# Graph attention layer, f32, one core: four more pieces of the adjacency handled in halves, and one early turn moved behind a maximum

**Profiler page.** How to read it: one execution, slowest core, us unless ns; L and a number is a source line. 1 busy time by engine, 2 the same in 40 slices (tenths; PEclk the granted TensorE clock), 3 DMA queues, 4 the chain that set the end, 5 groups by cost and what they waited for, 6 DMA issues and landing times.

```text
span 251.0 us, 2790 instructions
## 1 busy us (share of the span) xinstructions
PE 240.3 (96%) x801; PEld 126.3 (50%) x801; DVE 234.0 (93%) x385; ACT 173.6 (69%) x253; POOL 42.9 (17%) x81
## 2 busy tenths in 40 slices
PE   7789999989999999999999999999999999999991
PEld 6444444334444444444444444444444444799991
DVE  1989999989999999999999999999999999999834
ACT  0688768889887696996996669686976559404402
POOL 1029000000000024430430003300330004300612
PEclk9999999999999999999999999999999999999999
DMA  7999999999999999999999999999999990100001
GB/s 198 299 346 347 350 348 347 348 347 347 347 347 349 345 349 348 336 359 351 347 349 363 347 348 347 347 363 347 350 347 363 347 281 3 44 0 1 24 21 45
DMA packets 70386, 71.50 MB, mean 285 GB/s; under 512 B 3009, under 2 KB 68866, under 8 KB 70370
## 3 DMA queue, kind: packets, MB, share of 16 engines
q1 hardware_dynamic: 34754, 34.74, 44.2%
q10 hardware_dynamic: 34656, 34.67, 43.9%
q0 software_dynamic: 960, 1.90, 2.4%
HBM read 69.21 MB, written 2.10 MB: 284 GB/s over the span
## 4 chain that ended last, share of the span: by engine, by line
PE 77%; DMA 14%; DVE 3%; ACT 2%; issue 1%; SPq 1%; ACTq 0%
PE psum L919 64%; PE psum L924 11%; DMA adj_in<-in_adj_dram 11%; DMA x_raw<-in_x_dram 3%; ACT mask_bytes L457 1%; PE psum L913 1%; DVE adj_in L611 1%; SPq L263 1%; ACT mask_bytes L446 1%; DVE s_j L607 0%; DVE weights L771 0%; DVE mask_bytes L617 0%; ACTq L282 0%; PE psum L900 0%; ACT q_row L428 0%
## 5 line engine op out<-in xcount | busy, mean ns | idle before, releaser
L919 PE MATMUL psum<-weights,xj 128*128 128x512 f32 x448 | 193.9, 593 | 1.5 <-DVE weights L771 1.5
L771 DVE SCALAR_TENSOR_TENSOR weights<-q_row,r_j,mask_t 128x512 f32<-128x512 f32 x256 | 172.5, 741 | 0.5
L919 PEld LDWEIGHTS psum<-weights,xj 128*128 128x128 f32 x448 | 84.5, 190 | 106.5 <-issue 82.2
L457 ACT ACTIVATE mask_bytes<-adj_in 128x4096 uint8<-128x4096 int32 x27 | 97.5, 3613 | 26.3 <-DMA adj_in<-in_adj_dram 22.6
L666 DVE STREAM_TRANSPOSE mask_t<-mask_bytes 128x1024 uint32<-128x1024 uint32 x27 | 33.4, 1236 | 1.0 <-ACT mask_bytes L457 1.0
L924 PEld LDWEIGHTS psum<-xj,weights 128*128 128x128 f32 x256 | 28.8, 192 | 0.5 <-issue 0.5
L924 PE MATMUL psum<-xj,weights 128*128 128x128 f32 x256 | 28.9, 275 | 0.0
L371 POOL TENSOR_SCALAR neg_mean<-total 128x4 f32<-128x4 f32 x7 | 2.1, 295 | 148.4 <-ACT x_raw L470 148.3
L380 POOL DMA_DIRECT2D out_dram<-x_raw x28 | 14.6, 527 | 19.7 <-ACT x_raw L484 19.6
L470 ACT ACTIVATE x_raw<-x_raw 128x128 f32<-128x128 f32 x28 | 8.2, 294 | 11.2 <-DVE x_raw L714 11.2
L451 ACT ACTIVATE mask_bytes<-adj_in 128x2048 uint8<-128x2048 int32 x6 | 11.1, 1902 | 4.4 <-DMA adj_in<-in_adj_dram 4.4
(11 more groups left out here) (68 smaller groups left out, 85.0 us busy)
## 6 DMA issues: line engine op xcount, KB each, us to landing
adj_in<-in_adj_dram SPq DMA_DIRECT2D x60, 512.0 KB, 13.9
adj_in<-in_adj_dram ACTq DMA_DIRECT2D x60, 512.0 KB, 14.0
adj_in<-in_adj_dram ACTq DMA_DIRECT2D x8, 256.0 KB, 10.6
adj_in<-in_adj_dram SPq DMA_DIRECT2D x8, 256.0 KB, 11.2
out_dram<-x_raw POOLq DMA_DIRECT2D x28, 64.0 KB, 5.3
x_raw<-in_x_dram ACTq DMA_DIRECT2D x4, 128.0 KB, 3.4
x_raw<-in_x_dram SPq DMA_DIRECT2D x4, 128.0 KB, 3.7
x_raw<-in_x_dram ACTq DMA_DIRECT2D x2, 256.0 KB, 6.1
```

The source lines that it names most:

```text
L457: nc.scalar.activation(mask_bytes[:, g % BYTE_SLOTS, :, :, :], adj_in[:, g % ADJ_SLOTS, :, :, :], ACT.Sign).then_inc(bytes_ready, 1)
L771: nc.vector.scalar_tensor_tensor(weights[:, slot_of(g * PC + j), :], q_row[:, n * BANK:(n + 1) * BANK], r_j[:, c:c + 1], mask_t[:, g % MAS ...
L919: nc.tensor.matmul(banks[SUM_BANK[n % 2]][:, :], xj[:, c, :], weights[:, slot_of(g * PC + j), :], start=(c == 0), stop=(c == CHUNKS - 1)). ...
```

**Old kernel.**

| what | us |
|---|---|
| time, median of 3 runs (lowest to highest) | 252.11 (252.03 to 252.84) |
| time of the profiled execution, and its span | 252.82, 251.0 |
| PE busy / DVE busy / ACT busy | 240.3 / 234.0 / 173.6 |
| chain that ended last: PE / DMA / DVE | 77% / 14% / 3% |
| `weigh` (L771), 256 tiles, mean | 0.741 |
| turn of a whole piece (L666), mean; start to start of the next weight | 1.236; 1.17 |
| turn of a half (L679), mean; start to start of the next weight | 0.704; 0.74 |
| conversion of a whole piece (L457) / of a half (L451), mean | 3.613 / 1.902 |
| conversion of piece 4 begins / of piece 5 begins (both waited for their transfer) | 42.51 / 48.49 |
| conversion of piece 3 begins, after 2.12 us of waiting for its transfer | 36.47 |
| granted TensorE clock, share of full speed | 0.999 |

**Task.**

```python
# x: (4096, 128) f32, adj: (4096, 4096) int32 of 0 and 1, attn: (256, 1) f32
s_i = x @ attn[:128]
s_j = x @ attn[128:]
e = leaky_relu(s_i + s_j.T, negative_slope=0.2)
e = e + where(adj > 0, 0.0, -1e9)
alpha = softmax(e, axis=1)
y = x + alpha @ x
out = (y - mean(y)) / sqrt(var(y) + 1e-5)      # over the 128 features
```

**Patch.** Pieces 5 to 8 are converted and turned in halves too, the turn of the first half of piece 4 comes after weight 7 of piece 3 instead of weight 5, and the transpose of the first rows of piece 0 is taken out of `first_quarter` and stands behind the row maximum.

```diff
@@ -52,7 +52,7 @@
     BY_DVE = 1
     SECOND_HALF_AT = 3
-    HALVED = (0, 1, 2, 3, 4)
+    HALVED = tuple(range(9))
     TURN_AT = 5
@@ -70,7 +70,7 @@
-    LATE_TURNS = (0, 1, 2)
+    LATE_TURNS = (0, 1, 2, 3)
@@ -616,6 +616,10 @@
                 part = slice(0, P)
                 nc.vector.tensor_scalar(mask_bytes[:, 0, :, ROWS_HALF[h], part], split_rows(0, h)[:, :, :, part], 0.0, None,
                                         ALU.is_gt).then_inc(half_bytes_ready, 1)
+
+            def turn_first_quarter(h):
+
+                part = slice(0, P)
                 dve.wait_ge(half_bytes_ready, h + 1)
                 src = mask_bytes[:, 0, :, ROWS_HALF[h], part].bitcast(u32)
@@ -645,6 +649,7 @@
             nc.vector.reduce_max(smax[:, 0:1], s_j[:], X).then_inc(row_max_ready, 1)
+            turn_first_quarter(0)
             dve.wait_ge(max_spread, 1)
@@ -652,6 +657,7 @@
             dve.wait_ge(adj_loaded[0], 16 * Q)
             first_quarter(1)
+            turn_first_quarter(1)
```

**Predicted.** TensorE was taken to set the end from its first block product, VectorE nearly as slow. Of 1.9 us removed most is given back, at most 0.9 stays: 252.1 - 0.9 = 251.2 us, range 250.6 to 252.1.

**Effect.** The kernel needs nearly the same time, 0.33% less.

The changed kernel takes 251.51 us (median of 17 runs, 250.86 to 252.66) against 252.11 us for the kernel before, timed in turn with it (17 runs, 251.57 to 253.49). The ratio is 0.9967, 95% interval 0.9955 to 0.9980: faster by 0.33%, or 0.8 us, give or take 0.3. It is not the quotient of the two medians, which is 0.9976 and lies inside the interval. Timed again on another occasion it was 251.32 against 252.26 us, ratio 0.9965 (0.9949 to 0.9980). The profiled execution took 251.53 us, its span is 249.8 us. The two profiled executions differ by 1.3 us, more than the medians, because that of the kernel before (252.82 us) was longer than its usual one.

A forecast was written before the change was run, and what follows sets the result against it.

The forecast's parts named there:

- three waits come off TensorE's path: Ahead of the products and at steps 30 and 38: 0.4 us, 0.35 us and most of 1.18 us, together 1.9 us.
- late turn: Turn of piece 4: steps 30 and 31 pass before VectorE needs bytes that end at 44.4 us, saving 0.35 us.
- The earlier start: At TensorE's first block products: the row maximum no longer stands behind a transpose, so products start 0.4 us earlier.
- most is given back: VectorE, pieces 5 to 8: two half turns cost 2 x 0.74 us against 1.17, 0.31 more per piece, 1.24 in all.
- The new waits: TensorE at steps 78 to 86, after two residuals of 1.5 us: waits appear, limiting the gain to 0.9 us.
- 0.7 us of lead at step 86: Step 86 was ready at 95.6 us and TensorE wanted it at 96.3, in the kernel before.
- The ways to the other side: Ways to miss 251.2 us: a loss with about 252.9 us, or a larger gain with 250.9; slower had chance 0.08.
- later transfers would land late: Transfers issued behind a second half conversion land late; new waits around step 86 exceed the gain, about 252.9 us.
- piece 3 would land earlier: Transfer of piece 3: it lands earlier by the earlier start, the opposite miss, giving 250.9 us.

**Why the prediction came true, and what it sized wrongly.**

**The main cause.** The kernel is 0.33% faster (251.51 against 252.11 us, ratio 0.9967) because pieces of the adjacency from piece 5 on are converted and turned in halves, and of these it is piece 5 whose bytes TensorE had been waiting for. Step n is weight tile n, 8 per piece, and the turn of piece 5 stands ahead of step 38. In the kernel before, ScalarE began that piece when it landed, at 48.49 us, and had it whole at 52.1. VectorE waited 0.96 us for it and then turned it whole in 1.25 us, and TensorE stood still for 1.18 us at step 38. In the changed kernel the first half is converted by 50.2 us, VectorE does not wait there, and TensorE's wait is gone. With pieces 5 to 8 in halves and nothing else the kernel took 251.51 us against 252.26, ratio 0.9967 (0.9954 to 0.9979), the whole of the effect. With pieces 6 to 8 whole again in the changed kernel it took 251.61 us against 252.16, ratio 0.9976 (0.9961 to 0.9991): with piece 5 the only one added to the halves most of the effect stays, and whether the other three add to it is not settled. In the three kernels that convert piece 5 whole, 62.42 us passed each time from the begin of its conversion until TensorE turned back the sums of block 2. The changed kernel has 61.30 and 61.24 us.

**That three waits come off TensorE's path, together 1.9 us.** Near in sum and wrong in how it was split. TensorE turned back the sums of block 0 2.12 us earlier (73.58 against 75.70). But the three are not to be added. The moved transpose alone gave a ratio of 0.9998 (0.9988 to 1.0008), the late turn of piece 4 alone 0.9999 (0.9982 to 1.0016), since TensorE ran into step 38's wait all the same. In series ahead of one binding wait, time won is only waited away. The earlier start, forecast at 0.4 us, was 0.3 in the first two traces and not steady: with the moved transpose products began at 18.66 to 19.58 us, without it at 19.51 to 19.59. VectorE did not get its first weight earlier at all (18.43 against 18.36 us), as it then waited 0.59 us for a transfer. The late turn does count once piece 5 is halved: the kernel with the halves alone still had a 0.49 us wait of VectorE for bytes of piece 4 and began step 86 0.35 us later than the changed kernel; the medians don't separate the two.

**That most is given back, because two half turns cost VectorE more than a whole one.** Right in kind and not in amount: in the traces 0.8 of 2.1 us was given back, less than half, where 1.0 of 1.9 was forecast. VectorE was 2.13 us earlier at step 38 and 0.74 us earlier at step 70. Of the 1.39 us between, 0.54 is the rest of piece 5's turn, which the kernel before had behind it at step 38, and 0.85 is what four pieces in halves cost more than whole ones. VectorE then adds the residual of two finished blocks, 1.5 us each, and had no lead left at step 86, where TensorE had a new wait shown as 0.47 us. That this wait cost time is shown: with the residual of block 1 put five steps later it disappeared, the sums of block 2 were turned back 0.48 us earlier, and the kernel took 250.95 us (ratio 0.9949, 0.9933 to 0.9966) against 251.32 for the changed kernel beside it. That the half turns used up the lead is read from the distances. No run takes their cost away alone, as with pieces 6 to 8 whole VectorE waited 0.23 us for bytes of piece 6 and came to step 86 at the same 94.1 us.

**Where the sizes were off.** The prediction charged 0.74 us for every half turn, and had VectorE only 0.2 us earlier at step 86; it was 0.74 us earlier. Two terms make the difference. A turn of a first half takes 0.63 us to the next weight (50.56 to 51.18), and only that of a second half takes 0.75 (55.12 to 55.87). So a piece in halves costs 1.38 us against 1.17, 0.21 more and not 0.31; over pieces 5 to 8 that is 0.4 us less than was charged. The shorter distance stood already in the trace of the kernel before, at the first half of piece 4, from 44.45 to 45.08 us:

```profile
44.45 0.71 DVE L679 STREAM_TRANSPOSE mask_t<-mask_bytes 128x512 uint32<-128x512 uint32 x1 [0.48 <-ACT mask_bytes L451]
45.08 4.02 DVE L771 SCALAR_TENSOR_TENSOR weights<-q_row,r_j,mask_t 128x512 f32<-128x512 f32 x6
```

And VectorE stood 0.13 us earlier at step 24 already (39.03 against 39.16 us): 0.05 us of it from the opening, the rest from piece 3, converted from 36.27 us instead of 36.47. The new waits were expected at steps 78 to 86; only step 86 shows one.

**The time.** 251.2 us was forecast and 251.51 measured, and that this is so near is in part luck. The forecast let TensorE gain 0.9 us at most: 0.7 us of lead at step 86, and 0.2 us by which VectorE would be earlier there. With the measured 0.74 us in place of 0.2 the same sum gives 1.4 us, which fits the traces, where the turn back of block 2 came 1.3 us earlier. But the traces differ by more than the medians (0.6 us, and 0.9 when timed again), as the profiled execution of before was a long one: 0.7 us above its median, with piece 5 landing at 48.49 us, the latest of the eight traces. Thus a half turn sized too high and a trace of before that was too long cancelled each other.

**The ways to the other side.** That later transfers would land late, and the kernel lose: they did not, as conversions of pieces 5 and 6 began at 48.31 and 54.35 us, in the kernel before at 48.49 and 54.55. That piece 3 would land earlier through the earlier start cannot be told from chance: its conversion began at 36.27 us against 36.47, but also at 35.50 us with only the turn of piece 4 moved.

**The page on cutting instructions.** The Trainium skill, "Perfetto Trace Analysis", section "Optimizing Scalar/DVE Operations", says that instructions of ScalarE or VectorE may be broken up where these engines cause bubbles elsewhere without being saturated. The trace agrees for ScalarE (69% busy), where it took TensorE's 1.18 us wait away. VectorE (93% busy) is near to saturated, and there the broken-up turns cost 0.85 us of the lead that had hidden the residuals. The same section puts the fixed data-access cost of a VectorE instruction on SBUF at about 60 ns, with a profiled latency of about twice that. By that, one instruction more would cost about 0.12 us in the profile, an estimate. Measured here: two half turns last 2 x 0.704 us against 1.236 to 1.241 whole, 0.17 us more, and it is the measured cost that counts for this kernel.

**What to carry to other kernels.**

Where a fast producer and its consumer run at nearly the same rate (here 6.43 us of VectorE against 6.86 of TensorE for 8 tiles), follow the lead between them, step by step, and not the waits alone: an instruction added where there is no wait shortens the lead, and the bill comes at the next lump of other work, here 48 steps on. Of several waits in a row on one path, here only the removal of the last one that bound moved the end, so try the parts alone before crediting each with its own wait. After a cut that frees time early, look for the lump that now binds; moving one residual by five steps took another 0.48 us off TensorE's course in the traces (0.37 in the medians, whose ratios have overlapping intervals).

**What the runs showed of the hardware.**

- What a transpose costs on VectorE differs with what follows it. From the start of a 128x512 uint32 transpose to the start of the next weight tile it took 0.63 us when that tile reads another piece, and 0.73 to 0.75 in nearly all cases in which it reads what was just turned (0.80 once in each trace); the instruction's own duration was 0.70 to 0.71 us in both. So a tile that reads the transpose's output began 0.11 us later.
- A wait of TensorE shown in brackets understates what it costs here: where 0.35, 1.18 and 0.47 us were shown, the tile began 0.51, 1.45 and 0.72 us late against the rate of 0.858 us per tile. 0.16 us of each difference is the record of a 128x512 f32 matmul instruction (0.59 us), which is longer than the distance to its successor (0.43 us); the other 0.1 us of the last two lies in gaps too short for the list.
- The landing of piece 5 varied by 1.0 us between the eight profiled executions (begin of its conversion 47.51 to 48.49 us), and in the three kernels bound by it the end of the block products moved with it, one for one.
